# Graph network on one core: x as 132-number rows that carry the last edge's position, node stage and x[dst] stage merged into one

### Which function is being tuned?

```python
def gat_layer(x, src, dst, w, W, al, ar):            # H = 8, D = 16
    ft = (x @ W).reshape(N, H, D)
    el = jnp.einsum('nhd,hd->nh', ft, al)
    er = jnp.einsum('nhd,hd->nh', ft, ar)
    e = w[:, None] * jax.nn.leaky_relu(el[src] + er[dst], negative_slope=0.1)
    m = jax.ops.segment_max(e, dst, num_segments=N)
    ...
    a = ex / s[dst]
    out = jax.ops.segment_sum(ft[src] * a[:, :, None], dst, num_segments=N)
    return jax.nn.relu(out).reshape(N, H * D)

h = jnp.maximum(_layernorm(x, axis=-1), 0.0)
x1 = gat_layer(h, src, dst, edge_weight, W1, al1, ar1)
x2 = gat_layer(x1, src, dst, edge_weight, W2, al2, ar2)
x = x + jnp.concatenate([x1, x2], axis=-1) @ Wm + bm
h = jnp.maximum(_layernorm(x, axis=-1), 0.0)
xw = jnp.einsum('ni,rio->rno', h, W)                 # 8 relations
msg = xw[edge_type, src]                             # averaged per (relation, dst), summed per dst
out = agg + h @ root + bias
return x + jnp.where(out >= 0, out, alpha * out)
```

### Which lines change?

The host gives a second form of x, rows of 132 numbers of which the 129th holds the number "no edge". ScalarE's queue copies it, in 50 DMAs issued in the weights stage, into a table in the chip's memory. The node stage and the x[dst] stage become one (`first_phase`): 98 steps of three slots, a slot being one x[dst] block or one unit of 512 node rows; in the first half of the steps two blocks and one unit, in the second half three units. Statistics are taken for the three slots of a step at once. The unit's x + bm is added to its output by a matmul with the identity, and the output product is formed twice, once for the negative part and once for the sum. GpSimd gathers x[dst] and then, when the copy is complete, writes each node's last edge into its 132-number row. gat1 gathers x[src] and the position together out of that table, and writes x[src] to the table that the last stage reads. The counting of edges is cut into halves of its width and spread over other steps, with fewer buffers.

```diff
@@ -190,6 +192,11 @@
                     eng.dma_start(keep[name][:, j, :], tab["parts"][n]).then_inc(spread, 16)
             eng.wait_ge(spread, 2 * J * 16)
 
+        @block.scalar
+        def _(eng):
+            for k in range(EARLY_PIECES):
+                copy_rows(eng, keep, inp, tab, k)
+
...
-                                     ALU.mult, ALU.add).then_inc(ready, 1)
+            link(eng.scalar_tensor_tensor(end[:, :], goes_on[:, :], float(FAR), here[:, :], ALU.mult, ALU.add))
+            eng.tensor_scalar(keep["place"][:, :], end[:, :], float(AW), float(F), ALU.mult, ALU.add).then_inc(ready, 1)
             link.end()
 
 
...
+STEPS = 3 * NB
+HALF_STEPS = NB // 2
+UNITS = 2 * NB
+PIECES = 50
+EARLY_PIECES = 50
+def slot_block(n):
+    return 2 * (n // 3) + n % 3 if 0 <= n < 3 * HALF_STEPS and n % 3 < 2 else None
+def slot_unit(n):
+    if not 0 <= n < STEPS:
+        return None
+    if n < 3 * HALF_STEPS:
+        return n // 3 if n % 3 == 2 else None
+    return n - 2 * HALF_STEPS
+def copy_rows(eng, keep, inp, tab, k):
+    rows = slice(k * (N // PIECES), (k + 1) * (N // PIECES))
+    wide = lambda t: t[rows, :].rearrange("(a n) k -> a (n k)", a=80)
+    eng.dma_start(wide(tab["aug"]), wide(inp["x_aug"])).then_inc(keep["aug_copied"], 16)
+def first_phase(nc, keep, inp, tab, out):
...
+    XD, XN, YN, HN, HT, LOW, RES = 7, 6, 7, 3, 3, 2, 4
...
         @block.sync
         def _(eng):
+            def load(u):
+                s = u % XN
+                after(eng, y_ready, u - XN + 1)
+                eng.dma_start(flat(xn[s]), unit_rows(inp["x"], u).rearrange("(p j) f -> p (j f)", j=J)).then_inc(xn_loaded[s], 16)
+            for u in range(XN):
+                load(u)
             counts_loads(eng, ct, inp)
+            for n in range(STEPS + 5):
+                t, b, u = n // 3, slot_block(n), slot_unit(n)
+                if b is not None:
+                    s = b % XD
+                    eng.wait_ge(gathered[s], 64 * (b // XD + 1))
+                    eng.dma_start(tab["xd"][b, :, :], flat(xd[s])).then_inc(spilled[s], 16)
+                if u is not None and u + XN < UNITS:
+                    load(u + XN)
+                if n % 3 == 1 and EARLY_PIECES + t < PIECES:
+                    copy_rows(eng, keep, inp, tab, EARLY_PIECES + t)
+                if n == 45:
+                    counts_after(eng, ct, inp)
+                if n == 93:
+                    lanes_loads(eng, ct, keep, inp)
+                u = slot_unit(n - 5)
+                if u is not None:
+                    eng.wait_ge(res_ready, u + 1)
+                    if u == UNITS - 1:
+                        eng.wait_ge(stored[(u - 1) % RES], 16 * ((u - 1) // RES + 1))
+                    eng.dma_start(unit_rows(out, u).rearrange("(p j) f -> p (j f)", j=J), flat(res[u % RES])).then_inc(stored[u % RES], 16)
+            for s in range(XD):
+                eng.wait_ge(spilled[s], (NB - s + XD - 1) // XD * 16)
+            for s in range(RES):
+                eng.wait_ge(stored[s], (UNITS - s + RES - 1) // RES * 16)
+        @block.gpsimd
+        def _(eng):
             for b in range(NB):
+                s = b % XD
+                if b >= XD:
+                    eng.wait_ge(h_ready, 3 * ((b - XD) // 2) + (b - XD) % 2 + 1)
+                    eng.wait_ge(spilled[s], 16 * (b // XD))
                 for j in range(J):
                     at = b * J + j
                     eng.indirect_dma_start(
+                        xd[s][:, j, :], None, inp["x"][:, :],
                         bass.IndirectOffsetOnAxis(ap=keep["dst_at"][:, at:at + 1], axis=0)).then_inc(gathered[s], 16)
+            eng.wait_ge(keep["aug_copied"], 16 * PIECES)
+            for at in range(TILES):
+                eng.indirect_dma_start(
+                    tab["aug"].rearrange("n (k a) -> (n k) a", a=1),
+                    bass.IndirectOffsetOnAxis(ap=keep["place"][:, at:at + 1], axis=0),
+                    keep["numbers"][:, at:at + 1].bitcast(m.fp32), None,
+                    bounds_check=N * AW - 1, oob_is_err=False).then_inc(placed, 16)
+            eng.wait_ge(placed, 16 * TILES)
         @block.vector
         def _(eng):
             link = Link(eng, step, 0)
             link.begin(0)
+            eng.tensor_scalar(flat(alpha1), flat(keep["alpha4"]), -1.0, None, ALU.add).then_inc(bm_ready, 1)
+            eng.wait_ge(bm_ready, 2)
+            def negative_part(u):
+                eng.wait_ge(o_ready, u + 1)
+                after(eng, res_ready, u - LOW + 1)
+                eng.scalar_tensor_tensor(flat(low[u % LOW]), flat(p_o), 0.0, flat(alpha1),
+                                         ALU.min, ALU.mult).then_inc(low_ready, 1)
+            def result(u):
+                eng.wait_ge(low_ready, u + 1)
+                after(eng, stored[u % RES], 16 * (u // RES))
+                eng.tensor_tensor(flat(res[u % RES]), flat(p_f[u % 2]), flat(low[u % LOW]), ALU.add).then_inc(res_ready, 1)
+            for t in range(-1, NB + 2):
+                if on(t):
+                    step_scale(eng, link, st, t)
+                for k in range(3):
+                    done = slot_unit(3 * t + k - 2)
+                    if done is not None:
+                        negative_part(done)
+                    if not on(t + 1):
+                        if done is not None:
+                            result(done)
+                        continue
+                    n = 3 * t + 3 + k
+                    raw, b, u = st.raw[(t + 1) % 2], slot_block(n), slot_unit(n)
+                    if b is not None:
+                        eng.wait_ge(gathered[b % XD], 64 * (b // XD + 1))
+                        rows = xd[b % XD]
+                    else:
+                        eng.wait_ge(xn_loaded[u % XN], 16 * (u // XN + 1))
+                        after(eng, o_ready, u - YN + 1)
+                        eng.tensor_tensor(flat(y[u % YN]), flat(xn[u % XN]), p_bm[:, :], ALU.add).then_inc(y_ready, 1)
+                        rows = y[u % YN]
+                    if done is not None:
+                        result(done)
+                    if b is None:
+                        eng.wait_ge(y_ready, u + 1)
+                    for j in range(J):
+                        last = eng.bn_stats(raw[:, J * k + j, :], rows[:, j, :])
+                if on(t + 1):
+                    link.mark(last)
+                    step_variance(eng, link, st, t + 1)
+                for k in (2 * t, 2 * t + 1):
+                    counts_vector(eng, link, ct, keep, k)
         @block.scalar
         def _(eng):
             eng.preload_act_table_set(TABLE)
+            for n in range(-1, STEPS + 2):
+                t, k = n // 3, n % 3
+                if 0 <= n < STEPS:
+                    b, u = slot_block(n), slot_unit(n)
+                    after(eng, turned, n - HN + 1)
+                    step_relu(eng, st, h[n % HN], y[u % YN] if b is None else xd[b % XD], t, k).then_inc(h_ready, 1)
+                b, u = slot_block(n - 1), slot_unit(n - 1)
+                if 0 <= n - 1 < STEPS:
+                    if u is not None:
+                        after(eng, o_ready, u - HT + 1)
+                        to = hTn[u % HT]
+                    else:
+                        after(eng, z_ready, b - 1)
+                        to = hTd[b % 2]
+                    eng.wait_ge(turned, n)
+                    eng.activation(flat(to), p_t[(n - 1) % 2][:, :], ACT.Copy).then_inc(copied, 1)
+                b = slot_block(n - 2)
+                if b is not None and b % GB == GB - 1:
+                    eng.wait_ge(z_ready, b + 1)
+                    eng.activation(keep["er"][:, b // GB, :], p_z[:, :], ACT.Copy).then_inc(er_ready, 1)
+                if n == -1 or k == 1 and on(t + 1):
+                    step_guess(eng, st, t + 1)
         @block.tensor
         def _(eng):
+            eng.matmul(p_bm[:, :], keep["ones3"][:, :], keep["bm3"][:, :, :], start=True, stop=True).then_inc(bm_ready, 1)
+            for n in range(STEPS + 1):
+                if n < STEPS:
+                    eng.wait_ge(h_ready, n + 1)
+                    after(eng, copied, n - 1)
                     for j in range(J):
+                        last = eng.transpose(p_t[n % 2][:, j * 128:j * 128 + 128], h[n % HN][:, j, :], keep["ident"][:, :])
                     last.then_inc(turned, 1)
+                b, u = slot_block(n - 1), slot_unit(n - 1)
+                if b is not None:
+                    eng.wait_ge(copied, n)
+                    if b % GB == 0:
+                        after(eng, er_ready, b // GB)
+                    eng.matmul(p_z[:, :], slide(keep, 1, b), flat(hTd[b % 2]), start=b % GB == 0, stop=b % GB == GB - 1).then_inc(z_ready, 1)
+                if u is not None:
+                    eng.wait_ge(copied, n)
+                    after(eng, res_ready, u - 1)
+                    f = p_f[u % 2]
```

(189 more changed lines are left out.)

355 lines of the change are left out of this document (86 added, 269 removed).

### What does the profiler show before the change?

The page is one execution under the profiler, slowest core; times in us unless marked ns, Lnnn a source line. Parts: engine busy times, 40 slices in busy tenths (PEclk is TensorE's granted clock), DMA queues, the critical chain, the costliest instruction groups (busy, mean ns, idle before and its releaser), DMA issues. The chain is left out here.

```text
span 4480.4 us, 50783 instructions
## 1 busy us (share of the span) xinstructions
PE 3050.1 (68%) x11526; PEld 1774.2 (40%) x11526; DVE 2858.7 (64%) x7671; ACT 1836.0 (41%) x4227; POOL 2796.7 (62%) x2748
## 2 busy tenths in 40 slices
PE   0644555666634465578884587896788888888887
PEld 0433444454521132233332255564344444444443
DVE  3655666677734433267876144554888888888887
ACT  0433333444424344478772143443343433433333
POOL 0765666777758877577772777740556566555554
PEclk9655555555656555589997599999999999999999
DMA  4544555555542243247663999975434444444442
GB/s 56 130 118 116 126 128 126 138 145 145 150 150 87 86 155 102 84 137 224 199 204 118 53 185 168 189 182 157 111 101 110 113 108 118 113 111 115 117 111 74
DMA packets 502240, 577.98 MB, mean 129 GB/s; under 512 B 160737, under 2 KB 317321, under 8 KB 501675
## 3 DMA queue, kind: packets, MB, share of 16 engines
q1 hardware_dynamic: 414314, 455.41, 33.4%
q0 software_dynamic: 87808, 121.25, 18.2%
HBM read 300.54 MB, written 206.55 MB: 113 GB/s over the span
## 5 line engine op out<-in xcount | busy, mean ns | idle before, releaser
L1885 PE MATMUL rg_p_msg<-rg_of_rel,keep_wrel 128*128 128x512 f32 x1568 | 789.8, 606 | 0.3 <-DVE rg_of_rel L1721 0.2
L1680 POOL DMA_INDIRECT rg_far<-tab_delta,rg_at_edge x392 | 383.6, 979 | 513.0 <-issue 353.7
L444 POOL DMA_INDIRECT nd_xs<-in_x,nd_ids x392 | 398.7, 1017 | 315.3 <-issue 199.3
L1721 DVE SCALAR_TENSOR_TENSOR rg_of_rel<-rg_p_kind,rg_hT 128x512 f32<-128x512 f32 x784 | 534.0, 682 | 1.7 <-ACT rg_hT L1828 1.7
L1693 POOL DMA_INDIRECT out<-rg_res,rg_ends x392 | 397.5, 1014 | 201.0 <-issue 177.5
L870 POOL DMA_INDIRECT ds_x<-in_x,keep_dst_at x392 | 422.6, 1078 | 157.8 <-issue 115.6
L1472 POOL DMA_INDIRECT g_x<-tab_x,keep_at x392 | 381.8, 974 | 207.1 <-issue 116.8
L1208 POOL DMA_INDIRECT keep_at<-tab_pos,keep_src_at x392 | 392.7, 1002 | 163.7 <-issue 131.2
L448 POOL DMA_INDIRECT tab_pos<-nd_ids,nd_ends x392 | 419.5, 1070 | 119.4 <-issue 118.5
L1824 ACT ACTIVATE rg_h<-rg_y,rg_shift,rg_scale 128x128 f32<-128x128 f32 x784 | 312.3, 481 | 380.8 <-DVE rg_shift L353 380.8
L538 PE MATMUL nd_p_o<-keep_bias,keep_ones 3*125 3x512 bf16 x200 | 134.1, 670 | 473.9 <-ACT nd_hT L517 473.9
(11 more groups left out here) (250 smaller groups left out, 6729.0 us busy)
## 6 DMA issues: line engine op xcount, KB each, us to landing
g_wide<-g_weight SPq DMA_DIRECT2D x196, 256.0 KB
nd_x<-in_x SPq DMA_DIRECT2D x100, 500.0 KB
out<-nd_res SPq DMA_DIRECT2D x100, 500.0 KB
tab_xs<-nd_xs SPq DMA_DIRECT2D x98, 256.0 KB, 19.5
tab_xd<-ds_x SPq DMA_DIRECT2D x98, 256.0 KB, 2.1
g_x<-tab_xs SPq DMA_DIRECT2D x98, 256.0 KB, 4.6
tab_x1f<-g_x1f SPq DMA_DIRECT2D x98, 256.0 KB
tab_x<-g_x1e SPq DMA_DIRECT2D x98, 256.0 KB, 4.0
```

Of the source, the lines that this page charges most:

```text
L444: eng.indirect_dma_start(xs[s][:, j, :], None, inp["x"][:, :], bass.IndirectOffsetOnAxis(ap=ids[s][:, j:j + 1], axis=0)).then_inc(gathered ...
L1680: eng.indirect_dma_start(far[u][:, j, :], None, tab["delta"][:, :], bass.IndirectOffsetOnAxis(ap=at_edge[u][:, j:j + 1], axis=0)).then_inc ...
L1721: eng.scalar_tensor_tensor(of_rel[:, r, :], p_kind[u][:, :], float(r), hT[u][:, 0, :], ALU.is_equal, ALU.mult).then_inc(of_rel_ready, 1)
L1885: last = eng.matmul(p_msg[u][:, :], keep["wrel"][:, r, :], of_rel[:, r, :], start=(r == 0), stop=(r == R - 1))
```

### How fast was the old version?

| | us |
|---|---|
| time, median of 3 runs (lowest, highest) | 4466.44 (4457.73, 4474.09) |
| profiled execution: its time, its span | 4482.43, 4480.4 |
| TensorE busy | 3050.1 (68%) |
| VectorE busy | 2858.7 (64%) |
| ScalarE busy | 1836.0 (41%) |
| GpSimd busy | 2796.7 (62%) |

### What was predicted before the run?

The prediction took a chain through four engines to bound the merged stage, with the copy and gat1's gathers adding to it: 4466 + 123 + 150 + 50, about 4790 us, range 4330 to 5020, chance of slower 0.72.

### Faster or slower?

Slower: a run takes 6.7% more time than it did.

| | kernel before | changed | ratio, 95% interval |
|---|---|---|---|
| first measurement, us | 4466.68 (4457.73 to 4474.09) | 4762.05 (4756.19 to 4778.13) | 1.0668 [1.0635, 1.07] |
| second measurement, us | 4562.37 (4546.32 to 4573.74) | 4797.73 (4791.55 to 4802.04) | 1.0521 [1.0486, 1.0557] |

The change made the kernel slower, by 295 us in the first measurement and 235 in the second. The first profile after by stages: start (weights and edge rows), merged stage, gat1, gat2, last stage. The columns are those of the earlier trace rows: window, its length, busy us (instructions) of TensorE, of its weight loads, of VectorE, ScalarE and GpSimd, then granted clock, DMA share, GB/s.

The account below looks back on a forecast made before the run.

Parts of the forecast that it names:

- The merged stage is a chain and no longer follows GpSimd: Merged stage: a chain through four engines; three units take 20.5 us at full clock, TensorE idle about 7.
- Its size: Merged stage: 49 steps at 15.5 us, 49 at 21.5, plus 85 for counts and ends: 1900 against 1777 us.
- The copy holds back the weights: Start: the 52.8 MB copy lasts some 200 us and holds back the weights' loads and ScalarE, +150 us.
- gat1 waits for gathered x: gat1: x comes through 392 gathers, near 5.6 us a block, then the lag, +50 us.
- The strongest way to the other side: Merged stage: engines overlap, first half about 560 us, second 830, kernel about 4310; chance of faster 0.25.

### Why was the prediction right?

The forecast was 4790 us, slower; the first measurement gave 4762, the second 4798. The main cause of the outcome is a chain through four engines in the merged stage, where TensorE stood still for 5.6 us of every 20.48 in the second half: it ate the gain of the merge, 392 indirect DMAs off GpSimd and a stage of 577 us gone, so that the merged stage took 1824 us where the two before it took 1777. With VectorE taking up each unit one slot later, that stage took 1495. The copy (153 us at the start) and gat1 (81 us) then came on top in full.

- **The merged stage is a chain and no longer follows GpSimd.** Right. The forecast added up a step of three units to 20.5 us, with TensorE idle for 7 of them; the step took 20.48 with TensorE idle for 5.6. GpSimd could have done its 784 DMAs in some 1090 us (an estimate from the old x[dst] stage, where one was issued every 1.39 us), and it issued its last one 550 us before the end of the stage, which took 1824. Shown on the chip, for the second half: with VectorE taking up each unit one slot later, the same instructions ran in a step of 14.06 us, the stage in 1495, and the kernel in 4468, against 4798. With the output product formed once the stage took 1560 and the kernel 4546. These are 2.2% and 0.5% below the kernel before beside them (4566), so the loss lay in the chain and not in the merge as such. In the first half the later take-up saved only some 32 us; what holds that half is open.
- **Its size.** Forecast 1900, measured 1824. For the second half the forecast took 21.5 us a step, one more than its own sum; 49 steps of 20.48 made that 50 us too much. First half, counting and ends were put at 760 + 85 = 845 us and took some 820 (792 for the first half with the counting in it, some 30 for the rest). Within the step two errors cancelled, which is luck: TensorE at full clock was priced at 13.5 us for three units but took 14.9, because its granted clock was 0.52 in the first 5.17 us after each wait, so that the first unit took 6.5 us where the next took 4.1; and the idle time was 5.6, not 7.
- **The copy holds back the weights.** Forecast +150, measured +153. The reason held: the weights landed at 174.8 us instead of 17.65, when the copy was through. With the copy issued by SyncE inside the merged stage the start was back at 88 us, that stage no longer than before (1816), and the kernel took 4625, against 4798 for the changed kernel as it is. The length behind the forecast was wrong: the copy took under 170 us and not 200, since it ran at 326 GB/s. ScalarE, which the forecast saw held back too, had issued its last piece by 88.3 us and was not what the start waited for.
- **gat1 waits for gathered x.** Forecast +50, measured +81: the term was too small. The gathers were a little faster than forecast, 5.2 us a block and not 5.6; the stretch behind the last block was under-priced, at the 94 us that the forecast leaves for it, where it took 161. It took 155 before the change, so it is no cost of the change, and what the change added is the pace ahead of it. Loading x by plain DMAs brought gat1 from 676 to 614 us, so some 60 are the gathers' pace, 1.3 us each and four a block, against a chain that ran faster. The other 15 to 20, over the 593 and 599 of the kernel before, go with the write of x to the last stage's table or with the wider rows; that was not separated.
- **The two stages behind.** Not in the forecast, +15 us in the first pair; in the second pair they took 2053 us before and 2051 after. This is not an effect of the change that the runs can show.

Sum: +153 + 47 + 81 + 15 = 296 us, against 150 + 123 + 50 = 323 forecast. That the total came within 28 us is in part luck, since the merged stage was put 76 us too high and gat1 31 too low.

The strongest way to the other side (the first half at GpSimd's pace, 560 us, the second at 17 us a step, 830, the kernel 4310) came true by half, and only when the chain was opened: the second half then took 735 us, but the first 760, and the kernel 4468. Its own sum was also off, as 560 + 830 is 387 us below 1777 and gives 4279 and not 4310.

The Trainium skill's page "TensorE: Matmul & The Clock Gate", section "HAM oscillation — how this bites in real kernels", describes a kernel that waits between its pieces and so starts every piece at half clock. The trace agrees: after a wait of 5.6 us four transposes took 1.12 us, and the next four 0.60.

### What carries over to other kernels?

When two stages are merged to relieve one engine, follow one step of the new order through all engines before counting busy times: an engine queue is served in order, and a product taken up one slot too early put TensorE's whole work and VectorE's whole preparation one behind the other, worth 330 us here for one number in the code. A bulk copy with time to spare belongs where the DMA engines have room (share 0.30 here), not ahead of the small loads that the first stage waits for: that was worth 172 us. A gather that ran beside a stage unnoticed sets its pace once the stage's input comes through it, some 60 us here. The repairs were measured one at a time; no run joined them.

### What did the runs show of the hardware?

- The copy from memory to memory moved 326 GB/s with the DMA engines 98% busy; the node stage's 130 GB/s at share 0.50 had suggested some 260.
- While the copy ran from ScalarE's queue, the issue of a load on SyncE stood for up to 65.4 us (the 128-fold load of a 64-number table), though it was another queue; in the kernel before the same issue took 0.58 us. The Trainium skill's page "DMA: Bandwidth & Descriptors", section "Queues, rings and completion order", says that each DMA engine takes the queues in turn. No run here shows the turns themselves; the small loads came in last all the same, at 174.8 us.
- Opening the chain paid twice: TensorE's wait in a step fell from 5.6 to 1.5 us, and its granted clock in the second half rose from 0.83 to 0.96. Taking work off TensorE did the reverse for the clock: with one product its wait grew to 8.7 us and the clock of the stage fell from 0.81 to 0.71.
